# Block attention over an image: x and out laid by unit and column half, and a new order of the work on TensorE and VectorE

**Profile.** One profiled execution on the slowest core, in us unless ns is written; L12 is line 12 of the kernel. 1 busy time (PEld: TensorE's weight loads), 2 busy tenths in 40 slices (PEclk: granted clock), 3 DMA queues, 4 the chain that ended last, 5 costly groups with the idle time before them and its releaser, 6 DMA issues.

```text
span 224.8 us, 4657 instructions; the slowest of 8 cores (223.0 to 224.8 us)
## 1 busy us (share of the span) xinstructions
PE 185.4 (83%) x1736; PEld 77.3 (34%) x1736; DVE 142.2 (63%) x176; ACT 94.9 (42%) x200; POOL 1.8 (1%) x10
## 2 busy tenths in 40 slices
PE   6467896898989999898989898989898997956530
PEld 1223332424333334343434334243333443423200
DVE  0003383485968777677778694949687776777352
ACT  2064533254453535444537272635535365541000
POOL 3000000000000000000000000000000000000000
PEclk9999997999999999999999999999999999996755
DMA  3999999999999999999999999999999932976355
GB/s 120 218 290 301 291 334 342 339 342 339 418 283 263 343 343 329 320 330 320 327 334 327 319 322 327 330 327 317 340 346 412 340 138 83 375 283 238 135 180 182
DMA packets 16821, 66.57 MB, mean 296 GB/s; under 512 B 1312, under 2 KB 9632, under 8 KB 16800
## 3 DMA queue, kind: packets, MB, share of 16 engines
q1 hardware_dynamic: 16800, 66.28, 88.6%
HBM read 33.25 MB, written 33.03 MB: 295 GB/s over the span
## 4 chain that ended last, share of the span: by engine, by line
PE 43%; DVE 31%; DMA 9%; issue 7%; SPq 6%; DVEq 1%; ACT 0%; ACTq 0%
PE PS L413 16%; DVE X L312 15%; DVE OF L301 14%; PE PS L400 14%; PE PS L354 11%; DMA X<-x 9%; SPq L166 3%; PE PS L392 2%; DVE S L271 1%; SPq L169 1%; SPq L188 1%; DVEq L50 1%; DVE negmax L276 0%; ACT PT L243 0%; SPq L185 0%
## 5 line engine op out<-in xcount | busy, mean ns | idle before, releaser
L354 PE MATMUL PS<-X,par 128*32 128x496 f32 (+2 forms) x816 | 92.5, 570 | 7.5 <-DMA X<-x 5.7
L312 DVE SCALAR_TENSOR_TENSOR X<-PS,par,X 128x1024 f32<-128x1024 f32 (+1 forms) x64 | 78.8, 1252 | 26.4 <-PE PS L413 26.4
L238 ACT ACTIVATE QKG<-PS,par 128x512 f32<-128x512 f32 (+1 forms) x90 | 63.9, 724 | 45.0 <-PE PS L354 42.8
L413 PE MATMUL PS<-OF,par 32*128 32x512 f32 (+1 forms) x256 | 37.4, 650 | 21.0 <-DVE OF L301 12.4
L301 DVE STREAM_TRANSPOSE OF<-PS 128x1024 f32<-128x1024 f32 x16 | 34.1, 2130 | 29.4 <-PE PS L400 29.4
L354 PEld LDWEIGHTS PS<-X,par 128*32 128x32 f32 x816 | 22.0, 109 | 44.9 <-issue 41.2
L400 PE MATMUL PS<-GT,PT 128*128 128x256 f32 x128 | 34.6, 416 | 1.4 <-ACT PT L243 1.4
L296 DVE STREAM_TRANSPOSE GT<-QKG 128x1024 f32<-128x1024 f32 x16 | 19.8, 1238 | 17.8 <-DMA par<-params 17.8
L400 PEld LDWEIGHTS PS<-GT,PT 128*128 128x128 f32 x128 | 24.7, 204 | 17.9 <-issue 14.8
L413 PEld LDWEIGHTS PS<-OF,par 32*128 32x128 f32 x256 | 11.2, 186 | 47.7 <-issue 47.7
L243 ACT ACTIVATE PT<-PS 32x128 f32<-32x128 f32 x64 | 17.2, 269 | 17.5 <-PE PS L392 16.3
(11 more groups left out here) (14 smaller groups left out, 13.1 us busy)
## 6 DMA issues: line engine op xcount, KB each, us to landing
X<-x SPq DMA_DIRECT2D x28, 1008.0 KB, 22.1
out<-X SPq DMA_DIRECT2D x28, 1008.0 KB, 16.9
X<-x SPq DMA_DIRECT2D x4, 512.0 KB, 8.1
out<-X SPq DMA_DIRECT2D x4, 512.0 KB, 3.6
X<-x SPq DMA_DIRECT2D x4, 496.0 KB, 10.0
out<-X SPq DMA_DIRECT2D x4, 496.0 KB, 3.6
par<-params SPq DMA_DIRECT2D x1, 160.0 KB, 9.8
par<-params SPq DMA_DIRECT2D x1, 51.5 KB, 4.8
```

The costliest lines, as they stand in the source:

```text
L238: nc.scalar.activation(kept, rows, ACT.Identity, bias=bias[:, kind:kind + 1]).then_inc(qkg_kept, 1)
L312: nc.vector.scalar_tensor_tensor(out=place, in0=made, scalar=bias[:, OUT_BIAS:OUT_BIAS + 1], in1=place, op0=ALU.add, op1=ALU.add).then_inc ...
L354: mm = nc.tensor.matmul(made, W[:, PROJECTIONS[j][1], :], X[:, n % SLOTS, sides.start:sides.stop, r, columns(g)], start=True, stop=True)
L413: mm = nc.tensor.matmul(made, WO[quarter(r), :], OF[quarter(r), g, 2 * b:2 * b + 2, 0:width(g)], start=True, stop=True)
```

**Old kernel.**

| what | value |
|---|---|
| time, median of 3 runs (lowest to highest) | 226.38 us (225.54 to 228.56) |
| profiled execution: its own time / span of its slowest core | 226.46 us / 224.8 us |
| spans of the 8 cores | 223.0 to 224.8 us |
| mean granted TensorE clock of the 8 cores | 0.945 to 0.965 |
| PE, DVE, ACT busy | 185.4 us (83%), 142.2 us (63%), 94.9 us (42%) |
| DMA packets of the data queue | 16,800, 66.28 MB, 88.6% of 16 engines' span |
| HBM | 33.25 MB read, 33.03 MB written, 295 GB/s over the span |

**Reference program.**

```python
y = einsum('oc,bchw->bohw', w_ptg, x) + b_ptg       # 48 = 3 x 16 channels, padded to whole blocks
q, k, g = blocks of 16 tokens x 1024, one each from 16 channels
sa = softmax(einsum('bik,bjk->bij', q, k), axis=2)  # 16 x 16 for each block
o = einsum('bij,bjc->bic', sa, g)                   # put back in place as 16 channels
out = einsum('oc,bchw->bohw', w_out, o) + b_out + x
```

**Change tried.** The host lays x (and takes out) as [strip][unit][column half][partition][row][column][token], so a partition's part of one unit and column half is one run of 8,192 or 7,936 bytes and the whole part is contiguous. X has 8 slots of one unit in place of 4 of one strip; a load or a store moves a unit's column half. The tokens of one pixel column are neighbours in X, PSUM, QKG and OF. Projections and the out projection go by column half (4 pixel columns of all tokens) in place of by pairs of token rows. `add_x` adds two of the four rows of a column half. The orders on TensorE, ScalarE and VectorE are new: `project_out(u, 1)` moves behind the next unit's `turn_p` and fourth and fifth projections, `turn_g` moves to right behind `turn_o`, the adds of a unit's first half stand behind the next unit's `norm`, and those of the second half ahead of the next `turn_o`. Unit 0 is projected in whole column halves. The last unit's first out projection goes to banks 0 to 3, and three groups of 5 warm-up matmuls are put in the last unit.

```diff
-        X = sb("X", [128, SLOTS, SIDE, ROWS, WIDTH])
-        QKG = sb("QKG", [128, KINDS, PATCH, PADCOLS, SIDE])
+        X = sb("X", [128, SLOTS, PATCH * ROWS * TOK])
+        QKG = sb("QKG", [128, KINDS, GROUPS, PATCH, TOK])
...
-        OF = sb("OF", [128, GROUPS, SIDE, GCOLS * PATCH])
+        OF = sb("OF", [128, GROUPS, PATCH, TOK])
...
-        SCORE_BANK, PT_BANK, MIX_BANK, PROJ_BANK, OUT_BANK = 0, 1, 0, 2, 4
+        SCORE_BANK, PT_BANK, MIX_BANK, PROJ_BANK, OUT_BANK, WARM_BANK = 0, 1, 0, 2, 4, 3
...
+        def out_bank(u, h):
+            return MIX_BANK if (u, h) == (UNITS - 1, 0) else OUT_BANK
...
+        def dram_part(t, u, h):
+            n, g = divmod(u, GROUPS)
+            first = 128 * (g * HALVES * part_size(0) + h * part_size(u))
+            return t[n, first:first + 128 * part_size(u)].rearrange("(p f) -> p f", p=128)
+        def slot_part(u, h):
+            return X[:, u % SLOTS, h * part_size(u):(h + 1) * part_size(u)]
+        def slot_rows(u, h, r, count):
+            return slot_part(u, h)[:, r * row_size(u):(r + count) * row_size(u)]
...
+            load(0, 0)
+            sp.dma_start(par[:, first], params[:, first]).then_inc(w_loaded, 16)
+            load(0, 1)
+            sp.dma_start(par[:, rest], params[:, rest]).then_inc(rest_loaded, 16)
+            for u in range(1, SLOTS):
+                for h in range(HALVES):
+                    load(u, h)
+            for u in range(UNITS):
+                for h in range(HALVES):
+                    sp.wait_ge(out_kept, kept_before(u, h + 1))
+                    store(u, h)
+                ahead = u + SLOTS - 1
+                for h in range(HALVES):
+                    if SLOTS <= ahead < UNITS:
+                        sp.wait_ge(out_stored[ahead % SLOTS][h], times(ahead - SLOTS))
+                        load(ahead, h)
+            for u in range(UNITS - SLOTS, UNITS):
+                for h in range(HALVES):
+                    sp.wait_ge(out_stored[u % SLOTS][h], times(u))
...
+                    made = PS[:, proj_bank(u, j), 0:row_size(u)]
+                    kept = QKG[:, kind, g, PARTCOLS * h:PARTCOLS * (h + 1), 0:ntoks[g]]
...
+                        nc.scalar.activation(kept, made.rearrange("p (c t) -> p c t", c=PARTCOLS), ACT.Identity,
+                                             bias=bias[:, kind:kind + 1]).then_inc(qkg_kept, 1)
...
             keep(0, 0, PARTS)
+            exponential(0)
             act.wait_ge(pads_made, 1 + KINDS)
-            keep(1, 0, 1)
-            exponential(0)
-            keep(1, 1, 2)
+            keep(1, 0, 3)
             for u in range(UNITS):
                 keep_pt(u)
                 if u + 1 < UNITS:
-                    keep(u + 1, 2, PARTS)
+                    keep(u + 1, 3, PARTS)
+                if u + 2 < UNITS:
+                    keep(u + 2, 0, 1)
+                if u + 1 < UNITS:
                     exponential(u + 1)
                 if u + 2 < UNITS:
-                    keep(u + 2, 0, 2)
+                    keep(u + 2, 1, 3)
...
             def turn_o(u):
                 dve.wait_ge(mixed, u + 1)
-                nc.vector.transpose(OF[:, u % GROUPS, :, :].rearrange("p s (q t r) -> p q r t s", q=TILES, r=PATCH),
-                                    PS[:, MIX_BANK:MIX_BANK + 2, :].rearrange("p b (q r f) -> p (b q) r f", q=2, f=TILE)
+                nc.vector.transpose(OF[:, u % GROUPS, :, :].rearrange("p c (q t) -> p q c t", q=TILES),
+                                    PS[:, MIX_BANK:MIX_BANK + 2, :].rearrange("p b (q c f) -> p (b q) c f", q=2, f=TILE)
                                     ).then_inc(o_turned, 1)
-            def add_x(u, th):
-                n, g = divmod(u, GROUPS)
-                dve.wait_ge(out_made, BATCHES * u + th // 2 + 1)
-                place = X[:, n % SLOTS, th, :, columns(g)]
-                first = th % 2 * width(g)
-                made = PS[:, OUT_BANK:OUT_BANK + ROWS, first:first + width(g)]
-                nc.vector.scalar_tensor_tensor(out=place, in0=made, scalar=bias[:, OUT_BIAS:OUT_BIAS + 1], in1=place,
+            def add_x(u, h, pair):
+                dve.wait_ge(out_made, HALVES * u + h + 1)
+                place = slot_rows(u, h, 2 * pair, 2).rearrange("p (r f) -> p r f", r=2)
+                bank = out_bank(u, h) + 2 * pair
+                nc.vector.scalar_tensor_tensor(out=place, in0=PS[:, bank:bank + 2, 0:row_size(u)],
+                                               scalar=bias[:, OUT_BIAS:OUT_BIAS + 1], in1=place,
...
             for u in range(UNITS):
-                more = u + 1 < UNITS
+                if 0 < u < UNITS - 1:
+                    add_x(u - 1, 1, 0)
+                    add_x(u - 1, 1, 1)
+                if u == UNITS - 1:
+                    add_x(u - 1, 1, 0)
                 turn_o(u)
-                add_x(u, 0)
-                if more:
+                if u + 1 < UNITS:
+                    turn_g(u + 1)
                     mask_scores(u + 1)
                     maximum(u + 1)
-                add_x(u, 1)
-                if more:
                     add_halves(u + 1)
                     norm(u + 1)
-                    turn_g(u + 1)
-                add_x(u, 2)
-                add_x(u, 3)
+                if u == UNITS - 1:
+                    add_x(u - 1, 1, 1)
+                add_x(u, 0, 0)
+                add_x(u, 0, 1)
+            add_x(UNITS - 1, 1, 0)
+            add_x(UNITS - 1, 1, 1)
...
+                    if u:
+                        pe.wait_ge(qkg_kept, PARTS * u + j - 1)
+                    for r in range(ROWS):
+                        mm = nc.tensor.matmul(PS[quarter(r), proj_bank(u, j), 0:row_size(u)], W[:, kind, :],
+                                              slot_rows(u, h, r, 1), start=True, stop=True)
+                    mm.then_inc(projected, 1)
...
+                if (u, h) == (UNITS - 1, 1):
+                    pe.wait_ge(out_kept, kept_before(u, 0))
+                elif (u or h) and out_bank(u, h) == OUT_BANK:
+                    pe.wait_ge(out_kept, kept_before(u, h))
                 for r in range(ROWS):
-                    made = PS[:, OUT_BANK + r, 0:2 * width(g)].rearrange("p (s w) -> p s w", s=2)
-                    mm = nc.tensor.matmul(made, WO[quarter(r), :], OF[quarter(r), g, 2 * b:2 * b + 2, 0:width(g)],
+                    mm = nc.tensor.matmul(PS[:, out_bank(u, h) + r, 0:row_size(u)], WO[quarter(r), :],
+                                          OF[quarter(r), g, PARTCOLS * h:PARTCOLS * (h + 1), 0:ntoks[g]],
                                           start=True, stop=True)
                 mm.then_inc(out_made, 1)
-            project_first()
-            pe.wait_ge(pads_made, 1 + KINDS)
-            project(1, 0, 1)
+            project(0, 0, PARTS)
             score(0)
-            project(1, 1, 2)
             pe.wait_ge(rest_loaded, 16)
+            project(1, 0, 3)
             for u in range(UNITS):
+                last = u == UNITS - 1
+                if last:
+                    keep_warm(END_WARM_UPS)
                 turn_p(u)
-                if u + 1 < UNITS:
-                    project(u + 1, 2, 4)
+                if not last:
+                    project(u + 1, 3, 5)
+                if u:
+                    project_out(u - 1, 1)
+                if last:
+                    keep_warm(END_WARM_UPS)
                 mix(u)
-                if u + 1 < UNITS:
-                    project(u + 1, 4, PARTS)
+                if not last:
+                    project(u + 1, 5, PARTS)
+                if u + 2 < UNITS:
+                    project(u + 2, 0, 1)
+                if not last:
+                    score(u + 1)
+                else:
+                    keep_warm(END_WARM_UPS)
                 project_out(u, 0)
-                if u + 1 < UNITS:
-                    score(u + 1)
                 if u + 2 < UNITS:
-                    project(u + 2, 0, 2)
-                project_out(u, 1)
+                    project(u + 2, 1, 3)
+            project_out(UNITS - 1, 1)
...
+def pixels_by_unit(x, t_range):
+    strips, rest = x.shape[1] // STRIP, x.shape[2] // PATCH
+    pixels = x.reshape(x.shape[0], strips, SIDE, HALVES, PATCH // HALVES, rest, HALVES, PATCH // HALVES)
+    return pixels[:, :, :, :, :, t_range].transpose(1, 6, 0, 3, 4, 7, 5, 2)
+def block_columns(width):
+    middle = -(-width // (PATCH * SIDE)) * SIDE // 2
+    return slice(0, middle), slice(middle, width // PATCH)
...
```

More of the change, by code:

```diff
@@ L21, in block_attention_kernel @@
     AX = mybir.AxisListType
-    CH, HEIGHT, WIDTH = x.shape
+    CH = 128 // HALVES
+    STRIPS, STRIP_SIZE = x.shape
     ROWS = PATCH // HALVES
[L25 to L32, removed]
     GROUPS = 2
-    GCOLS = PADCOLS // GROUPS
-    TOK = SIDE * GCOLS
+    UNITS = GROUPS * STRIPS
+    SLOTS = 8
+    TILE = 32
+    TOK = 128
     NEAR = TOK // 2
-    TILE = 32
     TILES = TOK // TILE
-    RUN = ROWS * WIDTH
-    UNITS = GROUPS * STRIPS
-    BATCHES = SIDE // 2
```

(92 more changed lines are left out.)

27 lines of the change are left out of this document (12 added, 15 removed).

**Forecast.** The prediction took a ring of waits to bound the kernel, 12.0 us a unit before and 11.35 us through VectorE after, just above TensorE's 11.0. Sum: 226.4 - 10 (mid-run) - 3 (end) = 213 us, range 205 to 223.

**After the run.** Faster: a run takes 6.6% less time than it did.

| what | before | after |
|---|---|---|
| time, median (lowest to highest) | 227.14 us (225.54 to 228.56, 4 runs) | 211.92 us (210.89 to 213.75, 4 runs) |
| ratio, 95% interval | | 0.934 (0.925 to 0.944) |
| profiled execution: time / span of the slowest core | 226.46 / 224.8 us | 211.95 / 210.3 us |
| PE, DVE, ACT busy | 185.4, 142.2, 94.9 us | 187.2, 129.6, 90.3 us |
| DMA packets of the data queue | 16,800 | 9,504 |

The account below looks back on a forecast made before the run.

Parts of the forecast that it names:

- a ring through VectorE and not an engine's limit: Mid-run before the change: 12.0 us a unit from mix, turn_o, out projections, adds, turn of P and projections in turn.
- `turn_o` would take about 1.3 us: VectorE's transpose after the mix: falls from 2.13 to about 1.3 us by writing runs of 32 neighbours.
- the change opens the ring: Mid-run: second out projection moves behind the next turn of P, no longer idle for the adds; turn_o also gets shorter.
- TensorE's floor of 11.0 us a unit: Mid-run: TensorE, busy 22.0 of 24 us, would alone allow 11.0 us a unit.
- The new ring of 11.35 us: Mid-run: out projection 1.15, four adds 5.0, turn_o 1.3, scores to norm about 2.7, gaps about 1.2 us.
- Mid-run, 15 units of 0.65 us or 10 us: Saving claimed from the shorter period of a unit: 15 x 0.65 = 10 us.
- The end, 3 us: Last unit: 3 us off, with a last store of 1 MB instead of 0.5 MB standing against the gains.
- the two ways that were named: Last unit: warm-ups bring the mix from about 3.8 to 1.94 us; last second out projection stops waiting for adds.
- The start I leave as it is: Start of the kernel: no change in time was forecast.
- the higher demand: DMA in mid-run: 4.13 MB in 11.35 us asks for 364 GB/s against 328; loaded-ahead backlog avoids a stall.

**Why the prediction was right, and in which steps it was not.**

The main cause of the measured 15 us, with 8.8 of the 14.5 us between the two profiled spans (13 periods of 0.68 us), is the length of one VectorE instruction: the block transpose `turn_o` between the mix and the out projection. It wrote its output with a stride, successive elements 1,024 or 32 B apart, and took 2.13 us; with x laid by pixel column it writes runs of 32 neighbours in 1.24 us, and TensorE still reads contiguously. With the new layout and all the old orders the kernel took 213.30 us and the full change 211.92 us, against 227.14 us before; the period of a unit fell from 11.95 to 11.28 and 11.27 us. When a spare transpose brought the transposing back to 1.99 us, the period went back to 11.80 us with the old orders and 11.91 us with the new, and the times to 220.68 and 219.28 us. The layout of x is needed for it: with `turn_o` alone made contiguous in the old layout TensorE had to read its output 512 B apart, and the kernel took 240.12 us. The rest of the gain lies at the start and at the end.

- That the period was a ring through VectorE and not an engine's limit: right. Of 155.3 us over 13 units TensorE worked 143.0; it waited 8.6 us for `turn_o` and 3.7 us for the adds. With the new layout, the old orders and 1.99 us of transposing, 0.15 less than before, the period was 11.80 us, 0.15 less than before.
- That `turn_o` would take about 1.3 us because the other transpose of the same size, that of G, takes 1.24: right, 1.24 us. The Trainium skill, SBUF — State Buffer, in "Door 1: The DMA port swizzle", states that SBUF has 16-byte lines, so fp32 elements can lie at most 4 apart without a penalty. By that rule a stride of 32 B or more had to cost, and the trace agrees: 2.13 us against 1.24.
- That the change opens the ring by moving the second out projection out from behind the adds: this step failed. It did remove that wait from mid-run (3.7 us over 13 units before, none after), but a wait ahead of the scores took its place. With the new layout and the old orders the period was the same 11.28 us, and TensorE stood idle for the same 3.6 us in 13 units.
- TensorE's floor of 11.0 us a unit: right. Over the 13 units its busy time was 142.9 to 143.0 us in the kernel before, in the changed one, in the new layout with the old orders and in both with the longer transposing. The period of 11.27 us is this and 0.27 us of idle time.
- The new ring of 11.35 us, through the second out projection, four adds, `turn_o`, the scores and the softmax: the size came out, but partly by luck, as that ring did not bind. In mid-run the second out projection never waited for the adds. What TensorE waited for was ahead of the scores, 0.2 us in most units, until ScalarE's eviction of the sixth projection and `turn_o` had ended, the two within 0.04 us of each other in most units. The way through `turn_o` is second out projection, two adds, `turn_o`, scores, first out projection, four projections and the turn of P. With the longer transposing it bound in every unit: the scores started 0.15 us behind the end of `turn_o` in all 15.
- Mid-run, 15 units of 0.65 us or 10 us: measured 8.8 us over 13 periods and 0.7 in the last, 9.5 in all.
- The end, 3 us: measured 2.6 us (3.3 on the mean of the cores). Of the two ways that were named, the warm-ups failed. Without them the kernel took 211.07 us: they save 2.0 us in the mix and cost 2.15. The other, that the last out projection no longer waits for adds, is seen: the last two take 1.11 and 1.15 us back to back. In the new layout with the old orders the end took 15.2 us instead of 12.2, with out projections of 2.07 us each at a granted clock of 0.50 and two adds between them. Whether the bank for the last unit or the orders bring it was not run apart.
- "The start I leave as it is": this step failed. On the slowest core the kernel before had lost 3.5 us between units 0 and 1 (15.46 us where 11.95 was its period), by a load of strip 1 that landed at 35.78 us, for which TensorE stood idle for 1.70 us, and by projections and a mix at a granted clock of 0.57 behind the stall. The page showed that TensorE waited 5.7 us for X in all (the other 4.0 us in the first 18), and the prediction did not ask where. In the kernel after it never waits for X, on any core. Whether the loads' order by unit or their rate (257 in place of 222 GB/s over the first 20 us) removed the stall was not run apart. The stall was an extreme: the mean of the eight cores for this period was 13.2 us before and 11.7 after. On the slowest core the first `turn_o` came 1.4 us later, at a granted clock of 0.50 (1.2 GHz) from 10 to 15 us, after the warm-ups and a wait of 4.1 us for the first parameters; on four other cores of the same execution the clock of that stretch was 1.00 (2.4 GHz), and on the mean of the cores the first `turn_o` came 0.8 us earlier than before. Either way the start gave 2.3 to 2.4 us where the prediction had nothing.
- That the DMA engines would carry the higher demand: right, by the backlog. They stayed at a share of 0.99 and moved 338 GB/s where they had 328, not the 364 that a unit in 11.35 us asks for; no projection waited for X, and the hole late in the run, at a share of 0.18 before, filled to 0.96.

So 213 us against 211.92 measured is a sum of one term that was right (the transpose: 10 us against 9.5), one right in size and in half of its reason (the end: 3 us against 2.6), and one that was missed (the start: nothing against 2.4 us).

**What to carry to other kernels.**

Look in the chain of waits for an instruction that takes far longer than another of the same operation and size; here two transposes of 1,024 columns took 2.13 and 1.24 us, and three quarters of that difference came off every unit in mid-run. When both the writer and the reader of a tile need contiguous runs, change the layout that they share, on the host if need be (the host's own work is not in these times): moving the stride from one to the other made the kernel 6% slower. Look for single gaps early in the run, on all cores; a period times a count does not see them. And where an instruction waits for two things, compare the ends of both with its start before believing the profile's name for the wait: with the longer transposing it named an eviction for which the scores do not wait.

**What the runs showed of the hardware.**

- TensorE pays for a strided moving operand in fp32: an out projection of 8 matmuls took 2.0 us and the mean matmul 1,079 ns with neighbours 512 B apart, and 1.97 to 2.07 us and 1,109 ns with 32 B, against 1.04 to 1.15 us and 643 to 650 ns for contiguous reads. That was not expected, and two expectations failed by it.
- On VectorE a 128x1024 fp32 transpose out of PSUM takes 1.21 to 1.25 us with runs of 32 neighbours, 2.03 us with elements 32 B apart, and 2.13 us with 4 successive elements 1,024 B apart and those groups 32 B apart.
- ScalarE's 128x512 fp32 eviction fell from 0.73 to 0.69 us with contiguous reads and writes. In the new order the last of the six in a unit is one of the two things that end TensorE's wait of 0.2 us ahead of the scores.
- With 9,504 packets in place of 16,800 for the same 66.28 MB the rate of mid-run hardly moved, 328 to 338 GB/s at a share of 0.99.
